# Tokeniser of all eight batches in one step ahead of the loop, with the tokens kept in the output tensor

### What does this kernel compute?

```python
def _L0_tok_ref(x_batched, d_gamma_batched, Wq, bq, Wk, bk, Wv, bv, Wo, bo, prelu_a):
    x = x_batched.reshape(x_batched.shape[0], T, D_IN)
    q = x @ Wq + bq
    k = x @ Wk + bk
    v = x @ Wv + bv
    scores = jnp.einsum('btd,bsd->bts', q, k)
    retained = jnp.einsum('bts,bsd->btd', d_gamma_batched * scores, v)
    y = retained @ Wo + bo
    out = jnp.where(y >= 0, y, prelu_a * y)
    return out
...
h = _L0_tok_ref(x, L0_tok_d_gamma_batched, ...)
h = jnp.concatenate([jnp.broadcast_to(cls_tok, ...), h], axis=1)
h = h + _L0_attn_ref(_layernorm(h, axis=-1), ...)
...
```

### What does the change do?

The tokeniser leaves the loop. One new step, `tokenise()`, stands ahead of it and makes the tokens of all eight batches. The 64 slices of scores (index m, eight for each batch) run through in one sequence, with four buffers of `P` in place of two. The smaller work of the neighbouring batches is laid between them by the function `slot(b, s)`: after slice s of batch b, PE does one or two entries of the list `small`, and ACT and DVE take them out of one of three rotating PSUM banks (5 to 7). X is the transposes of x, Q, K and V the products, WO the output product with the PReLU, H the transposes back. Entries of batch b+1 come at s = 1, 3, 5 and 6, those of batch b-1 at s = 2 and 4. The sums of a batch have one PSUM bank (4); ACT copies them out by `take_sums`.

Wq and Wk are loaded twice side by side, so that q and k stand in both halves of the partitions. The two matmuls of a slice of scores then use rows 0 to 63 and rows 64 to 127, where each used 128 rows of which half were zeros.

The finished tokens are stored to `out[b]`. The loop begins with a step that loads `h` from `out[b]`; the layers and the store at the end are as before.

```diff
@@ -84,7 +84,7 @@
-        for name, cols in (("tWq", 64), ("tWk", 64), ("tWv", 64), ("tWo", 64), ("aWg", 256), ("wr", 1), ("rWg", 8),
+        for name, cols in (("tWq", 128), ("tWk", 128), ("tWv", 64), ("tWo", 64), ("aWg", 256), ("wr", 1), ("rWg", 8),
@@ -149,8 +148,9 @@
-        loads = [(W["tWq"][0:64, :], A["L0_tok_Wq"]), (W["tWq"][64:65, :], A["L0_tok_bq"]),
-                 (W["tWk"][0:64, :], A["L0_tok_Wk"]), (W["tWk"][64:65, :], A["L0_tok_bk"]),
+        loads = [(W["t" + n][0:64, half:half + 64], A["L0_tok_" + n]) for n in ("Wq", "Wk") for half in (0, 64)]
+        loads += [(W["tW" + n][64:65, half:half + 64], A["L0_tok_b" + n]) for n in "qk" for half in (0, 64)]
+        loads += [
@@ -989,119 +989,223 @@
-        def tokeniser(b):
...
+        def tokenise():
...
+            x_in = [flat[:, 512 * e:512 * e + 512].rearrange("p (t d) -> p t d", d=D) for e in range(2)]
+            qk2 = [(FA[:, 0, 0:T0], FA[:, 1, 0:T0]), (FB[:, 0, 0:T0], FB[:, 1, 0:T0])]
+            rets = [t[:, :, :].rearrange("p u n -> p (u n)").bitcast(fp32)[0:65, 0:T0] for t in pair_buffers[0]]
...
+            X, Q, K, V, WO, H = range(6)
+            ON_ACT = (X, Q, K, H)
+            small = []
+
+            def slot(b, s):
+
+                ahead, behind = b + 1 < B, b >= 1
+                if s == 1 and ahead:
+                    return [(X, b + 1, 0), (X, b + 1, 1)]
+                if s == 2 and behind:
+                    return [(WO, b - 1, 0), (WO, b - 1, 1)]
+                if s == 3 and ahead:
+                    return [(Q, b + 1, 0), (Q, b + 1, 1)]
+                if s == 4 and behind:
+                    return [(H, b - 1, 0), (H, b - 1, 1)]
+                if s == 5 and ahead:
+                    return [(K, b + 1, 0), (K, b + 1, 1)]
+                if s == 6 and ahead:
+                    return [(V, b + 1, 0)]
+                return []
+
+            small += [(X, 0, 0), (X, 0, 1), (Q, 0, 0), (Q, 0, 1), (K, 0, 0), (K, 0, 1), (V, 0, 0)]
+            n_front = len(small)
+            for b in range(B):
+                for s in range(8):
+                    small += slot(b, s)
+            small += [(WO, B - 1, 0), (WO, B - 1, 1), (H, B - 1, 0), (H, B - 1, 1)]
...
                 @block.sync
                 def _(sp):
+                    def load(b):
+                        sp.dma_start(x_in[b % 2], A["x"].rearrange("b o (t p) d -> b (o p) t d", p=128)[b]).then_inc(loaded[b % 2], 16)
+
+                    for e in range(2):
+                        sp.dma_start(hTs[e][:, 0:1], A["cls_tok"]).then_inc(cls_in, 16)
+                    load(0)
+                    load(1)
+                    for b in range(B):
+                        if b + 2 < B:
+                            wait_taken(sp, (X, b, 1))
+                            load(b + 2)
+                        wait_taken(sp, (H, b, 1))
+                        full = NT - 1
+                        sp.dma_start(out[b, 0:full * PT, :].rearrange("(t p) d -> p t d", p=PT), h_out[b % 2][:, 0:full, :]).then_inc(stored[b % 2], 16)
+                        sp.dma_start(out[b, full * PT:T, :], h_out[b % 2][0:T - full * PT, full, :]).then_inc(stored[b % 2], 16)
+                    for e in range(2):
+                        sp.wait_ge(stored[e], 32 * B // 2)
...
+                    def fill(n):
+                        kind, b, half = small[n]
+                        if n >= 3:
+                            wait_taken(pe, small[n - 3])
+                        bank = PS[:, 5 + n % 3, :]
+                        e, cols = b % 2, slice(512 * half, 512 * half + 512)
...
+                        elif kind == WO:
+                            pe.wait_ge(ret_out, 2 * b + half + 1)
+                            last = nc.tensor.matmul(bank[0:64, :], W["tWo"][:, :], rets[e][:, cols], start=True, stop=True)
...
+                    def weigh(m):
+                        b, s = m // 8, m % 8
+                        pe.wait_ge(decayed, m + 1)
+                        if s == 0:
+                            pe.wait_ge(dve_took, by_dve.index((V, b, 0)) + 1)
+                            if b:
+                                pe.wait_ge(ret_out, 2 * b)
+                        for c in range(2):
+                            last = nc.tensor.matmul(PS[64 * c:64 * c + 64, 4, :], vt[b % 2][:, s, :], P[:, m % 4, 512 * c:512 * c + 512], start=(s == 0), stop=(s == 7))
+                        last.then_inc(summed, 1)
+
+                    pe.wait_ge(made, 5)
+                    for n in range(n_front):
+                        fill(n)
+                    n = n_front
+                    for m in range(8 * B):
+                        b, s = m // 8, m % 8
+                        if s == 0:
+                            wait_taken(pe, (K, b, 1))
+                        if m >= 2:
+                            pe.wait_ge(decayed, m - 1)
+                        q, k = qk2[b % 2]
+                        for c in range(2):
+                            last = nc.tensor.matmul(PS[:, 2 * (m % 2) + c, :], k[64 * c:64 * c + 64, 128 * s:128 * s + 128],
+                                                    q[64 * c:64 * c + 64, 512 * c:512 * c + 512], start=True, stop=True)
+                        last.then_inc(scores, 1)
+                        if m:
+                            weigh(m - 1)
+                        for _ in slot(b, s):
+                            fill(n)
+                            n += 1
...
+                    def take_sums(b):
+                        act.wait_ge(summed, 8 * b + 8)
+                        if b >= 2:
+                            act.wait_ge(dve_took, by_dve.index((WO, b - 2, 1)) + 1)
                         for c in range(2):
+                            nc.scalar.activation(rets[b % 2][0:64, 512 * c:512 * c + 512], PS[64 * c:64 * c + 64, 4, :], ACT.Copy).then_inc(ret_out, 1)
+
+                    act.wait_ge(made, 5)
+                    for n in range(n_front):
+                        take(n)
+                    n = n_front
+                    for m in range(8 * B):
+                        b, s = m // 8, m % 8
+                        if s == 1 and b:
+                            take_sums(b - 1)
...
+                        if kind == V:
+                            nc.vector.tensor_copy(vt[e], bank.rearrange("p (t d) -> p t d", d=D)).then_inc(dve_took, 1)
+                        else:
+                            link(nc.vector.tensor_scalar(belows[half], bank[0:64, :], 0.0, prelu[:, :], ALU.min, ALU.mult))
+                            nc.vector.scalar_tensor_tensor(hTs[e][:, 1 + 512 * half:513 + 512 * half], bank[0:64, :], 0.0, belows[half], ALU.max, ALU.add).then_inc(dve_took, 1)
...
+                    for m in range(8 * B):
+                        b, s = m // 8, m % 8
+                        dve.wait_ge(scores, m + 1)
+                        if m >= 4:
+                            dve.wait_ge(summed, m - 3)
+                        nc.vector.tensor_tensor(P[:, m % 4, 0:T0].rearrange("p (a n) -> p a n", a=2), gammaT[:, s, :].rearrange("p (a n) -> p a n", a=2),
+                                                PS[:, 2 * (m % 2):2 * (m % 2) + 2, :], ALU.mult).then_inc(decayed, 1)
+                        for _ in slot(b, s):
+                            take(n)
+                            n += 1
@@ -1514,8 +1618,21 @@
+        tokenise()
         with nc.Fori(0, B) as b:
-            tokeniser(b)
+            with step("cleared", "loaded") as (block, cleared, loaded):
+                full = NT - 1
+
+                @block.gpsimd
+                def _(pool):
+                    nc.gpsimd.memset(h[:, full, :], 0.0).then_inc(cleared, 1)
+
+                @block.sync
+                def _(sp):
+                    sp.dma_start(h[:, 0:full, :], out[:, 0:full * PT, :].rearrange("b (t p) d -> b p t d", p=PT)[b]).then_inc(loaded, 16)
+                    sp.wait_ge(cleared, 1)
+                    sp.dma_start(h[0:T - full * PT, full, :], out[:, full * PT:T, :][b]).then_inc(loaded, 16)
+                    sp.wait_ge(loaded, 32)```

Two places in the order of the instructions. First PE, where the scores of a batch are made. This is a stretch of before, from the products step and the scores step of `tokeniser`: the q, k and v products, a step's end (the two branches), and the first slices. P is the decayed scores, FA holds q and k, step_1 counts what DVE has decayed.

```order
L1028 MATMUL PS<-xT,w_tWq 64x512 x2
L1028 MATMUL PS<-xT,w_tWk 64x512 x2
L1030 MATMUL PS<-w_tWv,xT 128x64 x8
L48 UNCONDITIONAL_BRANCH
L1045 UNCONDITIONAL_BRANCH [waits barrier_Pool_Activation_PE_DVE_SP_release]
L1056 MATMUL PS<-FA 128x512 x4
L1050 MATMUL PS<-P,FB 64x512 [waits step_1]
L1050 MATMUL PS<-P,FB 64x512
L1056 MATMUL PS<-FA 128x512 [waits step_1]
L1056 MATMUL PS<-FA 128x512
```

(33 more changed lines are left out.)

129 lines of the change are left out of this document (55 added, 74 removed).

### What did one profiled run look like?

One profiled execution on the slowest core, in us unless ns is written; L12 is line 12 of the kernel. 1 busy time (PEld: TensorE's weight loads), 2 busy tenths in 40 slices (PEclk: granted clock), 3 DMA queues, 4 the chain that ended last, 5 costly groups with the idle time before them and its releaser, 6 DMA issues. The chain is left out here.

```text
span 10665.7 us, 122011 instructions
## 1 busy us (share of the span) xinstructions
PE 7531.6 (71%) x38625; PEld 3796.8 (36%) x38625; DVE 5268.8 (49%) x11337; ACT 3460.0 (32%) x8283; POOL 749.2 (7%) x1147
## 2 busy tenths in 40 slices
PE   3967659676686766867578676776867767677776
PEld 1433324333242332423334233333433334333343
DVE  3745347353474534645346353563535635456444
ACT  0613216232162412524125241252412424234242
POOL 1000010000100001000010000100010000100001
PEclk7957669576695766857678586785767858677586
DMA  2001120010200102001020011100111001110011
GB/s 68 13 3 21 23 58 13 3 26 18 58 13 3 33 11 58 13 3 33 15 54 13 6 30 23 46 13 12 24 28 43 14 12 21 31 45 9 12 21 32
DMA packets 270582, 260.82 MB, mean 24 GB/s; under 512 B 87746, under 2 KB 214854, under 8 KB 269806
## 3 DMA queue, kind: packets, MB, share of 16 engines
q1 hardware_dynamic: 269870, 252.25, 10.5%
HBM read 175.58 MB, written 75.17 MB: 24 GB/s over the span
## 5 line engine op out<-in xcount | busy, mean ns | idle before, releaser
L771 DVE TENSOR_REDUCE partmax<-PS 114x1 f32<-114x342 f32 x5760 | 2575.8, 504 | 620.9 <-PE PS L651 471.2
L739 ACT ACTIVATE P<-PS 114x342 f32<-114x342 f32 x4192 | 1609.0, 460 | 1850.7 <-PE PS L671 1414.3
L651 PE MATMUL PS<-k_pair,q_pair 96*114 96x342 bf16 (+1 forms) x1584 | 605.0, 428 | 544.8 <-DMA parts<-scr_qa 281.4
L687 PE MATMUL PS<-P,vv 114*32 114x342 f32 x8384 | 815.0, 463 | 0.0
L862 PE MATMUL PS<-xT,parts 64*85 64x342 f32 (+1 forms) x1200 | 484.8, 520 | 197.8 <-POOL FB L923 113.9
L651 PE MATMUL PS<-parts 96*114 96x342 bf16 (+1 forms) x1584 | 610.4, 431 | 14.6 <-DVE partmax L771 12.5
L739 ACT ACTIVATE gates<-PS 114x342 f32<-114x342 f32 x1424 | 547.1, 461 | 190.8 <-PE PS L671 162.5
L651 PEld LDWEIGHTS PS<-k_pair,q_pair 96*114 96x114 bf16 (+1 forms) x1584 | 242.6, 154 | 869.3 <-DVE partmax L771 308.5
L671 PE MATMUL PS<-parts 99*114 99x342 bf16 (+1 forms) x1584 | 506.0, 322 | 8.1 <-ACT P L739 4.1
L671 PE MATMUL PS<-q_pair,k_pair 99*114 99x342 bf16 (+1 forms) x1584 | 497.2, 324 | 0.0
L864 PE MATMUL PS<-FB,parts 64*85 64x342 f32 (+1 forms) x1200 | 484.8, 520 | 0.0
(11 more groups left out here) (354 smaller groups left out, 11298.2 us busy)
## 6 DMA issues: line engine op xcount, KB each, us to landing
P<-scr_w SPq DMA_DIRECT2D x408, 171.0 KB, 3.2
scr_qa<-parts SPq DMA_DIRECT2D x96, 256.5 KB, 6.3
scr_ka<-parts SPq DMA_DIRECT2D x96, 256.5 KB, 6.6
k_pair<-scr_ka SPq DMA_DIRECT2D x32, 192.4 KB, 3.0
q_pair<-scr_qa SPq DMA_DIRECT2D x32, 192.4 KB, 3.6
parts<-scr_ka SPq DMA_DIRECT2D x32, 192.4 KB, 4.1
parts<-scr_qa SPq DMA_DIRECT2D x32, 192.4 KB, 4.3
FB<-scr_ka SPq DMA_DIRECT2D x32, 192.4 KB, 4.1
```

What stands on the lines that cost most here:

```text
L651: last = nc.tensor.matmul(o[:, 0:CW], q[0:rows_a, t // 3, PT * (t % 3):PT * (t % 3) + PT], chunk(k[0:rows_a], kc), start=True, stop=not (m ...
L687: last = nc.tensor.matmul(accumulator(s, u), vv[:, j, 32 * v:32 * v + 32], ring(m, u), start=(j == 0), stop=(j == n_keys(stages[s][1]) - 1))
L739: nc.scalar.activation(ring(m, u), PS[0:PT, n % 3, 0:CW], ACT.Exp).then_inc(raised, 1)
L771: nc.vector.tensor_reduce(part[:, s % 2, row_of(u), t % 3, kc:kc + 1], PS[0:PT, 3 + n % 3, 0:CW], AX.X, ALU.max).then_inc(taken, 1)
```

### What were the times without the change?

| | us |
|---|---|
| median of 3 runs | 10666.17 (10664.86 to 10676.96) |
| the profiled execution, its time | 10667.05 |
| its span | 10665.7 |
| PE busy over the span | 7531.6 (71%) |
| DVE busy | 5268.8 (49%) |
| ACT busy | 3460.0 (32%) |

### Did it help?

The edit saved 1.6% of the run time.

The changed kernel takes 10508.27 us by its median, the kernel before 10671.56 us: a ratio of 0.9839, 95% interval 0.9817 to 0.9861. That is 1.6% faster; forecast were 1.7% and 10486.5 us, with a range of 10464 to 10530. One disturbed execution of the changed kernel (17647.96 us) lies in its median and is left out of the ratio; the three others took 10487.45 to 10517.74 us. The profiled one took 10498.8 us, 168.25 us less than that of before.

The account below looks back on a forecast made before the run. No engine is full; the tokeniser's serial chain lies on the path eight times, and PE sets the new step's pace. 10667.05 - 452.0 + 37.2 + 232.4 + 1.9 = 10486.5 us, range 10464 to 10530.

Parts of the forecast that it names:

- What binds, and the overlap: Tokeniser: one serial chain of 56.5 us, eight times on the path; in the new step batches overlap and PE sets the pace.
- A slice of 2.07 us: New step: scores 0.85 + 0.20 and sum 0.85 + 0.16 us, against 2.93 before; 64 slices, 132.5 us.
- The rival that they would not overlap: Scores in the new step: row halves do not run side by side, 55 us more, 10541 us; chance 0.05.
- Small work, 9.25 us a batch: New step: X, Q, K, V, WO and H in PE's list at clock 1.00; seven batches pay it, 64.8 us.
- the new wait: New step: a batch's first sum waits for ACT to copy the sums before it; 0.3 us seven times, 2.1 us.
- Start, cold slices, end: New step: 16.4 us until the scores, 3.0 more for first slices at clock 0.50, 13.6 from last sum through store.
- the clock rival: New step: PE's short waits and 65-row products bring the clock to 0.50; step 397 us, 10651 us; chance 0.06.
- What stays in the loop: Loop's head: loading h by two DMAs and a barrier, 4.65 us a batch, bounds 3.8 and 5.6; eight times, 37.2 us.
- signs of being wrong: Batches over 31 us apart, clock falling between small slots, or the loop's head waiting longer for h than for x.
- What was taken as nothing: Loop's way back stays as before; ACT table load, moved to the first layer, and POOL's clearing cost nothing.
- removed: Tokeniser in the loop: eight stretches of 56.5 us leave it, 452.0 us.
- step and setup: Ahead of the loop: the new tokeniser step adds 232.4 us, four more setup DMAs add 1.9 us.

Follow-up runs that it names:

- Experiment 3: The old tokeniser, word for word, run for all batches ahead of the loop with tokens stored and loaded again, against the kernel before: 1.0076.
- experiments 1 and 2: First: changed kernel with scores on all 128 rows again, 0.9888 to the kernel before. Second: kernel before with only the scores split by row halves, 0.9946.
- the pairs: Changed kernel with PE's order in the new step made two slices' scores, then two slices' sums: 0.9823 to the kernel before.
- Experiment 4: Changed kernel with all of a batch's small work behind its last slice instead of spread over six: 0.9855 to the kernel before.
- the two kernels with early loads: Changed kernel with the next batch's tokens loaded at the loop's end, 0.9813 to the kernel before; the same with slices ordered in pairs, 0.9787.

### Why was the prediction right, and where it was not?

**What binds, and the overlap.** As reckoned. PE is busy 192.36 of 195 us, the batches overlap, and nothing of the old chain is left but its start and end. Experiment 3 shows that the gain comes from the overlap and the row halves and not from the move: the move alone is 0.76% slower.

**A slice of 2.07 us.** Exact, and for the reason given: the earlier trace rows carried it, experiments 1 and 2 show the row halves (0.86 us), the pairs the changes of form (0.35 us measured, 0.36 reckoned). The rival that they would not overlap falls.

**Small work, 9.25 us a batch, and 0.3 us for the new wait.** A batch is 25.92 us, against 8 x 2.07 + 9.25 + 0.3 = 26.1. The wait is there with 0.34 us.

**Start, cold slices, end.** The first scores came 17.0 us in (16.4 forecast, though the terms written there add up to 16.7), the loop's first load 14.9 us behind the last sum's start (13.6, though WO took only 1.90 us; the store to the head's first load, 347.90 to 355.06, is 7.2 us and not 4.8, and this store has the head's 114 and 113 partitions). Between them lie 198.8 us against 202.4 forecast. About 1.0 of the difference is the last sum, which the prediction counts twice, among the 64 slices and in the end; the batches give 1.3; and the cold slices cost 1.3 us and not 3.0: the first sum starts 3.40 us behind the first scores, of which two scores at full pace are 2.12, and at 144.70 it already has the fast length of 1.08 us. In all 230.8 against 232.4.

**The clock.** Held at 1.00 from 145 to 340, as in the experts' stretch that the prediction took it from; the clock rival falls for this order. Experiment 4 shows that the order is part of it: with the small work in one block the clock fell four times.

**What stays in the loop.** The step that failed: "I take 3.9 + 0.75 = 4.65 us", eight times 37.2. Measured are 49.95 us, 12.8 more and, with 6.24, above the bound of 5.6 a batch. It is one of the prediction's own signs of being wrong, that the head waits longer for h than for x: 6.24 less the barrier's 0.73 is 5.5 us, against 3.06 and 3.87. The error was in "it was of like size, also a large and a small transfer": the bytes are alike, the partitions are not (114 and 113 against 128), and with them the number of DMA engines. Splitting both loads brought the transfers to 297 GB/s and the head to 4.61 us, which shows the cause; that this is so near the 4.65 is in part chance, since four issues stand in it. The second issue on SP, the reason the text gave for its upper bound, is not what the head of the changed kernel waits for: it ends at 357.02, 3 us ahead of the last packets.

**What was taken as nothing.** The way from the store to the next load became 0.7 us shorter a batch; the move alone, with the same head, has it as well (10.43 us, 10.41 in the changed kernel, 11.13 before). The ACT table load did cost nothing: the first layer, where it went, is 0.1 us shorter on average. The layers' 10.0 us more stay open. By layer the differences are of both signs, from -0.3 to +1.1 us a batch. The largest is in the fifth layer, 205.45 us a batch against 204.32 before; the other versions without the tokeniser in the loop have 204.7 to 205.8, so this one may be an effect of the change, for which no run has a reason. Between the traces of the two kernels with early loads, whose loops are the same instructions, the layers differ by 63 us (10033.6 and 9970.7), so a total of 10 us is no evidence of one.

The chain of errors is thus 12.8 (head) + 10.0 (layers) - 5.1 (way round) - 3.5 (removed, 455.5 and not 452.0) - 1.8 (step and setup) = 12.4 us; between the 10486.5 us and the profiled execution's 10498.8 lie 12.3. Errors of 22.8 and -10.4 us partly cancel in it, which is luck. The median, 10508.27 us, lies within the range but 3 us above the 10465 to 10505 that the forecast's own chance of 0.68 was given for; the profiled execution lies within them.

### What carries over to other kernels?

Before a load is priced by another of the same bytes, compare the partition counts: here 128 and 112 ran at nearly 300 GB/s, 114 at about 105 and 113 at 18. A transfer of the same shape elsewhere in the trace is the better row, here the store at the loop's end. Moving a serial stage out of a loop gained nothing by itself here; reckon what its steps overlap with there, and pay the store and load that the move brings. Where PE alternates between two forms of matmul, order the work so that it changes half as often; that was worth 0.35 us for each pair of slices.

### What was not expected of the hardware?

A load of 113 rows of 256 bytes (28 KB) took some 1.7 us at 18 GB/s, nearly three quarters of the time of the 228 KB ahead of it. With four loads in the head the transfers became faster and SP's way to the first issue longer, 11.56 us against 10.41 from store to load, most of it in the jump back to the loop's start. Sums over the same layer instructions differed by up to 63 us between executions of kernels that differ only ahead of the loop.
